# Normalising the heads of the sample ahead between the two halves of the scores, in two of four attentions

## What was changed

The call of `normalise(b - 1, o)` in DVE's attention step stood behind both halves of the scores, for every attention that uses this function (the first, second and last). In the second and the last, and in the steps in which a sample b exists, it now stands between the halves: after the first half's subtraction and the feed-forward work that also stands there, and ahead of the second half's maximum. The first attention, and the last step of each stage, keep the old place. The operations and their number stay as they were, and nothing changes on the other engines.

```diff
@@ -1159,11 +1159,13 @@
                             if exists(b + 2):
                                 ln_stats(dve, st, b + 2, s)
                             five_maximum(dve, b + 3)
+                        if a > 0 and half == 0 and exists(b - 1):
+                            normalise(b - 1, o)
                 if a == 3 and exists(b):
                     five_weigh(dve, b + 3)
                 if beside and not exists(b):
                     tern_add(dve, k)
-                if exists(b - 1):
+                if exists(b - 1) and not (a > 0 and exists(b)):
                     normalise(b - 1, o)
                 if b == NB and a == 1:
                     group_apply(dve, st + 1, 0, 0, 1)
```

## What the kernel has to compute

```python
x = x + tanh(g_xattn[1]) * L1_xattn(_layernorm(x), ctx, ctx, ...)
...
x = x + tanh(g_xattn[3]) * L3_xattn(_layernorm(x), ctx, ctx, mask, ...)

def L1_xattn(Q, K, V, w_q, w_k, w_v, w_o):
    q = (Q @ w_q).reshape(b, n, 16, 16)
    k = K @ w_k
    v = V @ w_v
    scores = einsum('bnhd,bmd->bhnm', q, k) * scale      # -inf above the diagonal
    attn = einsum('bhnm,bmd->bnhd', softmax(scores), v).reshape(b, n, 256)
    return attn @ w_o

def L3_xattn(query, key, value, mask, ...):              # 16 heads of keys and values, biases
    scores = where(mask == 0, -inf, einsum('nhsd,nhtd->nhst', q, k) / 4)
    out = einsum('nhst,nhtd->nhsd', softmax(scores), v)
    return out.reshape(N, S, E) @ Wo.T + bo
```

## The kernel as it stood

| | |
|---|---|
| median of 3 runs | 739.15 us (737.65 to 744.13) |
| the profiled execution | 741.97 us, span of its slowest core 738.7 us |
| spans of the 8 cores | 726.6 to 738.7 us |
| busy on the slowest core | PE 620.9 us (84%), DVE 399.0 (54%), ACT 277.4 (38%), POOL 244.9 (33%) |
| chain that ended last, by engine | PE 51%, DMA 18%, DVE 14%, issue 9%, ACT 5%, POOL 3% |

### One profiled run, no edit

How to read it: one execution, slowest core, us unless ns; L and a number is a source line. 1 busy time by engine, 2 the same in 40 slices (tenths; PEclk the granted TensorE clock), 3 DMA queues, 4 the chain that set the end, 5 groups by cost and what they waited for, 6 DMA issues and landing times.

```text
span 738.7 us, 16266 instructions; the slowest of 8 cores (726.6 to 738.7 us)
## 1 busy us (share of the span) xinstructions
PE 620.9 (84%) x6550; PEld 451.3 (61%) x6550; DVE 399.0 (54%) x941; ACT 277.4 (38%) x524; POOL 244.9 (33%) x347
## 2 busy tenths in 40 slices
PE   6999896898988999899998978989977975565657
PEld 5777774676865658777776767777856432222224
DVE  2778883587875212677766847786764321111112
ACT  1545543146544223445454423465553221111110
POOL 2165347313853312334343424221014431111111
PEclk9999998599998999999999988999998995677768
DMA  7990000000030000000000008700050999999981
GB/s 217 278 317 5 1 2 0 1 2 1 1 115 1 0 1 0 2 3 2 2 3 2 4 1 270 302 1 3 1 228 14 320 342 349 344 346 348 335 302 65
DMA packets 12074, 83.66 MB, mean 113 GB/s; under 512 B 3392, under 2 KB 4800, under 8 KB 7360
## 3 DMA queue, kind: packets, MB, share of 16 engines
q1 hardware_dynamic: 8128, 80.65, 32.1%
q0 software_dynamic: 2560, 1.06, 0.6%
q10 hardware_dynamic: 1312, 0.92, 0.5%
HBM read 79.99 MB, written 1.05 MB: 110 GB/s over the span
## 4 chain that ended last, share of the span: by engine, by line
PE 51%; DMA 18%; DVE 14%; issue 9%; ACT 5%; POOL 3%; ACTq 0%; DVEq 0%; POOLq 0%
DMA weights_early<-in_experts 10%; DMA expert_slot<-in_experts 6%; PE ps L1311 4%; PE ps L868 4%; PE ps L1869 4%; PE ps L1858 4%; PE ps L932 4%; PE ps L940 4%; DVE nm L1148 3%; PE ps L981 3%; DVE probs L1153 2%; PE ps L2082 2%; PE ps L1257 2%; ACT wide L1456 2%; PE ps L2101 2%
## 5 line engine op out<-in xcount | busy, mean ns | idle before, releaser
L2184 DVE COPY o_part<-ps 128x256 f32<-128x256 f32 x32 | 13.6, 425 | 118.6 <-PE ps L2101 116.3
L2050 POOL DMA_DIRECT2D o_all<-o_part x64 | 32.1, 506 | 121.7 <-DVE o_part L2184 121.5
L1148 DVE TENSOR_REDUCE nm<-ps 128x8 f32<-128x1024 f32 x48 | 58.5, 1219 | 18.2 <-PE ps L932 18.1
L932 PEld LDWEIGHTS ps<-kT,qm 32*128 32x128 f32 x768 | 48.4, 192 | 21.6 <-issue 21.6
L1153 DVE TENSOR_TENSOR probs<-ps,nm 128x1024 f32<-128x1024 f32 x48 | 58.8, 1224 | 1.7
L932 PE MATMUL ps<-kT,qm 32*128 32x128 f32 x768 | 57.8, 290 | 0.0
L940 PE MATMUL ps<-const,probs 128*128 128x128 f32 x384 | 53.1, 285 | 4.6 <-ACT probs L1057 4.5
L302 POOL TENSOR_TENSOR veps<-mv,const 128x1 f32<-128x1 f32 x48 | 11.0, 229 | 137.5 <-DVE mv L297 130.0
L1057 ACT ACTIVATE probs<-probs 128x1024 f32<-128x1024 f32 x48 | 49.7, 1056 | 15.1 <-DVE probs L1153 15.0
L940 PEld LDWEIGHTS ps<-const,probs 128*128 128x128 f32 x384 | 45.9, 147 | 8.4 <-ACT probs L1057 7.0
L1110 ACT COPY probs<-ps 128x1024 f32<-128x1024 f32 x48 | 47.9, 1027 | 7.4 <-PE ps L940 7.0
(11 more groups left out here) (276 smaller groups left out, 1425.9 us busy)
## 6 DMA issues: line engine op xcount, KB each, us to landing
weights_early<-in_experts SPq DMA_DIRECT2D x12, 2048.0 KB, 27.3
expert_slot<-in_experts SPq DMA_DIRECT2D x8, 2048.0 KB, 41.0
wide<-in_experts SPq DMA_DIRECT2D x3, 2048.0 KB, 35.4
weights_mid<-in_experts SPq DMA_DIRECT2D x3, 2048.0 KB, 37.4
after_slot<-in_experts SPq DMA_DIRECT2D x3, 2048.0 KB, 41.5
groups_slot<-in_experts SPq DMA_DIRECT2D x3, 2048.0 KB, 45.3
weights_early<-in_weights SPq DMA_DIRECT2D x1, 2377.5 KB, 25.8
weights_early<-in_weights SPq DMA_DIRECT2D x1, 2180.0 KB, 17.2
```

The lines of the kernel that those rows point to most:

```text
L932: last = pe.matmul(ps[:, g, j * P:(j + 1) * P], qm[rows, s, j % 2, j // 2, :], kT[rows, s, j // 2 % KEY_TILES[a], :], start=False, stop=Tr ...
L1148: dve.tensor_reduce(most, scores, AX.X, ALU.max).then_inc(S["max_done"], 1)
L2050: eng.dma_start(o_all[CT * t + e:CT * t + e + 1, :, :], o_part[CT * t:CT * t + NB, i:i + 1, :])\
```

## A guess before measuring

The prediction took a one-step loop of waits through TensorE, DVE's second half, its exponential and the output projection to bound both attentions. Losses of 15 and 16 us gave 739 + 31 = 770, stated as 768 us, between 757 and 780.

## On the chip

The kernel now needs 7.3% more time.

The changed kernel takes 798.12 us (median of 4 runs, 794.4 to 807.63) where the kernel before takes 739.78 us (the three runs above and a fourth). The ratio is 1.073, with a 95% interval of 1.068 to 1.077: slower, by nearly twice what was forecast. The shapes and the work are the same; the profiled execution of the changed kernel has a span of 792.6 us on its slowest core (780.4 to 792.6 over the cores), 53.9 us more than before.

What follows compares the result with a forecast made beforehand.

Steps and rivals of the forecast that it cites:

- the way: Whole kernel: slower by over 1%, chance 0.95; within 1% 0.03, faster by over 1% 0.02.
- the wait that sets it: Both attentions: DVE's second maximum waits for the turned heads, starting 2.76 us later in the second, 3.8 in the last.
- the length of the loop: Both attentions: most steps grow, by up to 3.0 us each; 15 us in the second, 16 in the last.
- step 7: Last step counted in each attention: loses 0.7 us in the second, about 0.9 in the last.
- the last three: Steps 4 to 6 of the second attention: forecast to lose 2.8 to 3.0 us each.
- the four steps that were given 2.4 us each: Steps 1 to 4 of the last attention, with routing: forecast to lose about 2.4 us each.
- the sum: Whole kernel: 739 + 31 = 770 us, from 15 us in the second attention and 16 in the last.
- would push it up: TensorE's new gaps: a lower granted clock there would raise the forecast time; no size given.
- nothing behind absorbs it: Experts' phase after the last attention: starts later as a whole, since its loads refill slots only as experts finish.

## Afterwards

### Why the prediction was right about the way and about half of the size

**Right: the way, and the wait that sets it.** The prediction said that the second half of the scores would have to wait for the heads to be turned, which TensorE does late in its step, and that the output projection and the next scores stand behind that half. In the steps read in the changed kernel DVE idles 2.5 us (second attention) and 2.85 us (last one) between the halves until the heads are turned, and TensorE waits 2.6 to 2.8 us for the second exponential. With the wait alone put into the kernel before, and normalising left in its old place, the kernel took 781.76 us, 5.3% more than before, where the change costs 7.3%.

**Right: the length of the loop.** The prediction added up 15 us for the second attention and 16 for the last, 31 us in all; a step is one sample's turn, and without step 7, which it gave 0.7 and 0.9, these are 14.3 and 15.1. With TensorE's gap filled by ten small multiplications a step, so that its clock stayed at full speed, the steps 0 to 6 took 14.3 and 14.7 us more than before, and the kernel 771.75 us: a ratio of 1.041, or 30 us. The forecast of 768 us lies 0.5% beside that. The sums agree better than their terms, and that much is luck. In the second attention the steps 1 to 6 grew by 3.0, 1.6, 1.2, 2.5, 4.2 and 1.8 us, where the last three were given 2.8 to 3.0 each. In the last one the first of the four steps that were given 2.4 us each grew by only 0.8, since on the core of these rows it had run at a clock of 0.89 before; on the six cores without that the last attention took 95.7 us before, 16.3 less than with the gap filled.

**Wrong: the sum left the clock out.** The prediction took every duration of TensorE from the trace of before, where the granted clock is 1.00 in nearly all of these steps, and named a lower clock only as something that "would push it up", at no price and outside the range. In the changed kernel TensorE stands idle for 2.3 to 2.8 us in each of the steps 1 to 6, and behind ten of these twelve waits its clock falls to the lower of its two levels, 1.2 instead of 2.4 GHz: a granted clock of 0.51 for 3.5 us behind one wait, and of 0.50 for 13 us behind another. Eight transposes of the same shape take 1.96 us behind the wait and 1.07 ahead of it, and the whole kernel's multiplications 649.6 us instead of 620.9, 25 of these 29 us in the steps 0 to 6 of the two attentions. This is the missing term. Keeping the clock up by filling the gap takes the ratio from 1.073 to 1.041, 3.2% or some 24 us of 740; over the steps 0 to 6, which the change made 26.8 and 24.9 us longer, it is 26.8 - 14.3 = 12.5 us in the second attention and 24.9 - 14.7 = 10.2 us in the last.

The Trainium skill, in "TensorE: Matmul & The Clock Gate", section "HAM oscillation — how this bites in real kernels", tells of a wait, there for a DMA, that recurs in every round of a loop and throttles TensorE again each time, so that the loss is paid in every round. The trace agrees for most rounds: the clock fell behind the wait in one step after another, 0.72 to 0.88 in the mean of four steps running of the second attention and 0.81 to 0.83 in the four steps with routing of the last one. It does not for all: behind a wait of 2.72 us in the second attention and one of 2.60 us in the last one the clock stayed at 1.00.

**The main cause of the outcome, then:** the wait for the turned heads between the two halves. With normalising's own 0.7 to 0.95 us behind it, it lengthens the loop of most steps by 2 to 3 us, as was forecast (30 us in all), and by the gaps that it opens on TensorE it lowers the clock (24 us more).

**Right: nothing behind absorbs it, nearly.** The phase of the expert multiplications, which follows the last attention and goes to the end, began 58.7 us later and took 4.8 us less of 167.5, on the slowest core of each execution; on one and the same core it took 0.1 to 3.2 us less. The two attentions are also independent of each other: with the second alone changed the kernel took 771.14 us (1.036), with the last alone 764.31 (1.028), and in each case the other attention kept its old step and its full clock.

**Wrong in an experiment's own expectation.** The first filling, with 20 multiplications, was expected to fit into the gap of 2.3 to 2.8 us; each multiplication ran as two instructions, the 20 took 4.6 us, and the kernel took 787.19 us, because the filling itself came to stand in the loop. Halved, it took 2.4 us and fits the gap.

**Left open:** turning the heads earlier in TensorE's order, so that DVE finds them ready between the halves, was not tried. Nor is it settled why the clock did not fall behind two of the twelve waits, and why it came back after 3.5 us behind one and only after 13 us behind another.

### What to carry to other kernels

Before moving an operation ahead of another in an engine's order, look up in the trace when its input is ready: an in-order engine passes the wait on to all that follows, here to the exponential, the transposes and the next scores. Where a change opens a gap of some microseconds on a TensorE that was busy almost without a break, work the sum out a second time with its work at the lower clock for a part of the round, and let the range take in both; here the clock cost 24 us where the longer loop cost 30. A cheap test for it is to fill the gap with multiplications that nothing reads, and to measure first that they are shorter than the gap.

### What the hardware showed that was not expected

Waits of 2.3 to 2.8 us on TensorE, once in a step of 13 us and more, were followed by the lower level of its clock in ten of twelve steps. The length of the wait alone does not tell. With the wait for the heads alone put into the kernel before, the clock fell behind a wait of 1.42 us (0.69 in the mean of the 5.6 us behind it), and behind others of 1.85 and 1.73 us it stayed at 1.00. In the kernel before, TensorE waited 1.32 us in each routed step of the last attention, and the clock was at 1.00 behind all four waits. And it did not come back alike: behind a wait of 2.3 us the clock stayed at 0.50 for 13 us of unbroken work, behind one of 2.8 us at 0.51 for 3.5 us.
